# Attention's weights loaded and split every third tile of the first expert stage; pool 0's stores and two transposes in another order

## The chip, the cores and the metric

The kernel runs on one core of a Trainium2 chip. The metric is the time of one execution on the device in microseconds; the median of the runs counts. "PE" is TensorE, "DVE" VectorE, "ACT" ScalarE, "POOL" GpSimd and "SP" SyncE, which here only issues transfers and waits.

## What is computed

The input x has 4 batches of 512 tokens with 256 values each, in fp32. Three residual blocks follow one another:

```python
x = x + 0.5 * ffn(layernorm(x))     # 16 experts of width 96, each token to its best 2
x = x + attention(layernorm(x))     # 16 heads, 4 KV heads, head size 128, rotary, causal
x = x + 0.5 * ffn(layernorm(x))     # the same experts
```

The expert of a token is `down(silu(gate(x)) * up(x))`; the two chosen experts' softmax weights are normalised to a sum of 1.

## The kernel before, in words

**Expert stages.** A token's row goes to HBM twice, once per chosen expert, sorted by expert (POOL scatters them with indirect transfers into `xs`). The sorted rows are cut into tiles of 128 rows. The first expert stage has pool 0 (batch 0, 23 tiles, numbers 0 to 22) and pool 1 (batches 1 to 3, 39 tiles, numbers 23 to 61); the second stage has pools 2 (39 tiles) and 3 (23 tiles). In a step `s` of the stage PE does in this order: the gate and up products of tile `s`, the transposes of tile `s+2` (`tile_transposes`, L1702), the register load of the next expert, the down product of tile `s-2` (`down`, L1648), the transpose of the hidden values of tile `s-1` (`h_transpose`, L1716), and what is put `beside` the tiles. ACT does silu(s), the copy of the transposes of `s+2`, the copy of the hidden transposes of `s-1`. DVE does the product with up (L1239) and the eviction of tile `s-2` (`evacuate`, L1245), which also scales each row by its expert's weight.

**SP's order.** SP issues the loads of row tiles (`load_tile`, L776) and the stores of results (`store_tile`, L781) from one list, written out in `tiles` (L783). Ten row tiles fit in the ring of loads (`XR`), eight results in the ring of stores (`RING`). Ahead of load m SP issues all stores below a bound `due`, and a store waits for DVE's eviction of its tile. Ahead of the first load of the second pool, tile 23, `due` is `first.ns - RING`, so the stores up to tile 14 come first. The load itself waits for the scatter of its pool's rows and for the eviction of the tile ten before it.

**Pool 0's results.** When the last store of pool 0 (tile 22) has landed, POOL gathers the results back with eight indirect transfers that add to x of batch 0 (`gather`, L1584): four for the first expert of four groups of 128 tokens, then four for the second, each of which waits for the first of its group. DVE's `first_norm` at pool 1's steps 12 to 15 (steps 35 to 38 of the stage) waits for both and normalises batch 0 for the attention (L1068).

**The attention's weights.** They come in 20 units of 256 KB (`UA`; 12 for the projections, `UQ`, and 8 for the output). ACT issues the load of a unit (`load_unit`, L848), later ACT writes its rounded upper part (`weights`, L853) and DVE the rest (`weights_low`, L1235, one step behind). 18 of them (`LATE`) lie in the first expert stage: unit u is loaded in step 1+2u and split in ACT's step 9+2u. The other two are loaded by SP after the stage. From pool 1's step 25 on (step 48 of the stage), PE does projections of batch 0 beside every second tile (rotary on ACT, DVE and POOL, L976, L1593, L1596); ahead of the first it waits until 18 units are split. The output projection of batch 0 comes after the stage.

Of the kernel before, what the change touches and what calls it, by code (L numbers as in the profile page):

```python
# [57 lines left out]
def program(nc, A, z, ctx):  # L58

    B, S, D, E, F, T, K, G, KV, N = z.B, z.S, z.D, z.E, z.F, z.T, z.K, z.G, z.KV, z.N  # L60
    pools = []
# [10 lines left out]
    def sem(name):  # L72
        return ctx.enter_context(nc.semaphore(name))
# [91 lines left out]
    ys = [nc.dram_tensor(f"ys{q.p}", (q.ns * P, D), F32) for q in pools]  # L165

    RING, XR, FR, GR = 8, 10, 4, 16
    w_in = [sem(f"w_in{n}") for n in range(2)]
    raw_in = [sem(f"raw_in{u}") for u in range(z.UA)]
    x_in = [sem(f"x_in{b}") for b in range(B)]  # L170
# [3 lines left out]
    w_lo = sem("w_lo")  # L174
# [195 lines left out]
    AHEAD = 2  # L370
# [305 lines left out]
    def has_tile(n, at):  # L676
        return pools[2 * n].tiles <= at < pools[2 * n + 1].end
# [21 lines left out]
    LOAD_FROM, SPLIT_FROM, LATE = 1, 9, z.UA - 2  # L699

    def split_at(at):
        u, odd = divmod(at - SPLIT_FROM, 2)
        return u if odd == 0 and 0 <= u < LATE else None

    def load_at(at):
        u, odd = divmod(at - LOAD_FROM, 2)
        return u if odd == 0 and 0 <= u < LATE else None

    def pair(n, j):
# [42 lines left out]
    @block.sync  # L752
    def _(sp):
        def router_constants(q):
            sp.dma_start(ROUTE[q.p]["cf"][:], A["cf"]).then_inc(cf_in, 16)

        def rank_constants(q):
            sp.dma_start(ROUTE[q.p]["cb"][:], A["cb"]).then_inc(cb_in, 16)

        def zero_rows(n):  # L760
            end = pools[n].pairs
            sp.dma_start(xs[n][end:end + P, :], zeros()).then_inc(zero_out[n], 16)

        def load_tile(q, s):
            at = q.tiles + s
            if s == 0:
                sp.wait_ge(begin_done, q.p + 1)
            first = nc.values_load(begin[s:s + 1, q.p:q.p + 1], engines=[mybir.EngineType.SP], min_val=0, max_val=q.pairs,
                                   skip_runtime_bounds_check_because="the table holds the least of that and a place")
            if s == 0:  # L770
                sp.wait_ge(scattered[q.p], 16 * q.nt)
                if q.n == 0:
                    sp.wait_ge(zero_out[q.p], 16)
            if at >= XR:
                sp.wait_ge(y_evac, at - XR + 1)
            sp.dma_start(tile_at(q, at), xs[q.p][bass.ds(first, P), :]).then_inc(xg_in[at % XR], 16)  # L776

        def store_tile(q, s):
            at = q.tiles + s
            sp.wait_ge(y_evac, at + 1)  # L780
            sp.dma_start(ys[q.p][s * P:(s + 1) * P, :], yo(at)).then_inc(y_out[at % RING], 16)  # L781

        def tiles(first, second, then=lambda: None):  # L783


            loads = [(first, s) for s in range(first.ns)] + [(second, s) for s in range(second.ns)]
            out = 0
            for m, (q, s) in enumerate(loads):
                if m == XR:
                    then()  # L790
                due = first.ns - RING if m == first.ns else m - XR + 1
                while out < due:
                    store_tile(*loads[out])
                    out += 1
                load_tile(q, s)
            while out < len(loads):
                store_tile(*loads[out])
                out += 1

        for b in range(B):  # L800
            sp.dma_start(x[:, b], A["x"][b]).then_inc(x_in[b], 16)
            if b == 0:
                sp.dma_start(ident[:], A["ident"]).then_inc(ident_in, 16)
                router_constants(pools[0])
                rank_constants(pools[0])
        sp.wait_ge(zero_set, 1)
        zero_rows(0)
        zero_rows(1)
        gate_up_weights(sp, 0)
        down_weights(sp, 0)  # L810
        sp.dma_start(identb[:], A["identb"]).then_inc(mask_in, 16)
        sp.dma_start(causal[:], A["causal"]).then_inc(mask_in, 16)
        tiles(pools[0], pools[1])
        for r in range(RING):
            sp.wait_ge(y_out[r], stored(last_in(r, NFIRST)))
        for u in range(LATE, z.UA):
            sp.dma_start(unit(u)[2], A["wattn"][u]).then_inc(raw_in[u], 16)
        sp.wait_ge(proj_done, projected(0))
        router_constants(pools[2])
        sp.wait_ge(proj_done, projected(1))  # L820
        rank_constants(pools[2])
        sp.wait_ge(proj_done, projected(KV - 1))
        gate_up_weights(sp, 1)
        sp.wait_ge(pv_done, (B - 1) * PB + tiles_before(LAST_GROUP))
        down_weights(sp, 1)
        sp.wait_ge(wo_done, (G // 2) * ((B - 1) * UB + 2 * T))
        def last_constants():
            sp.wait_ge(pt_done, B * PB)
            router_constants(pools[3])
            rank_constants(pools[3])  # L830

        tiles(pools[2], pools[3], last_constants)
        for b in range(B - 1):
            sp.wait_ge(gadd_done, 2 * T * (b + 1))
            sp.dma_start(A["out"][b], x[:, b]).then_inc(out_done, 16)
        for t in range(T):
            sp.wait_ge(gadd_done, 2 * T * (B - 1) + 2 * (t + 1))
            sp.dma_start(A["out"][B - 1][:, t], x[:, B - 1, t]).then_inc(out_done, 16)
        sp.wait_ge(out_done, 16 * (B - 1 + T))
# [806 lines left out]
    def _(pe):  # L1646
# [79 lines left out]
        def beside(q, i):  # L1726
            if q.p == 1 and i - q.ns in BESIDE["pe"]:
                do(0, BESIDE["pe"][i - q.ns])
            elif q.p == 1 and i == 22:
                pe.wait_ge(axn_done, 2)  # L1730
                for kk in range(K):
                    for t in range(T):
                        ins = nc.tensor.transpose(ps[:, A0BANKS[kk], t * P:(t + 1) * P],
                                                  a0_row(t)[:, kk * P:(kk + 1) * P], ident[:])
                ins.then_inc(a0T_done, 1)
            elif q.p == 1 and 0 <= i - 25 < 2 * (G + 3) and (i - 25) % 2 == 0:
                if i == 25:
                    pe.wait_ge(w_lo, LATE)
                    pe.wait_ge(ax_hi, K)
                    pe.wait_ge(ax_lo, K)  # L1740
                r = (i - 25) // 2
                task(0, -1, FIRST[r], counts=first_counts(r))
            elif q.p == 2 and i == 0:
                project(B - 1, UB - 1, 0)
                project(B - 1, UB - 1, 1)
            elif q.p == 2 and i in (6, 7):
                logit_transposes(pools[3], i - 6)
            elif q.p == 2 and i in (8, 9):
                logits(pools[3], i - 8)
            elif q.p == 2 and i == 17:  # L1750
                ranks(pools[3])

        def experts(n):


            e = {}

            def load_expert(at):
                q = pool_of(at)
                if at == q.tiles:  # L1760
                    pe.wait_ge(tab_done, q.p + 1)
                e[at] = expert_of(q, at - q.tiles)

            load_expert(pools[2 * n].tiles)
            for q, i, at in steps(n):
                if has_tile(n, at):
                    gate_up(q, at, e[at])
                if has_tile(n, at + 2) and (n == 0 or i + 2 >= AHEAD or q.p == 3):
                    tile_transposes(pool_of(at + 2), at + 2)
                if has_tile(n, at) and has_tile(n, at + 1):  # L1770
                    load_expert(at + 1)
                if has_tile(n, at - 2):
                    down(q, at - 2, e[at - 2])
                if has_tile(n, at - 1):
                    h_transpose(at - 1)
                beside(q, i)


# [87 lines left out]
        def project(b, k, half):  # L1866
            g = (k // T) % KV
            pe.wait_ge(a_lo, b * UB + k + 1)
            if b == 0 and k == 0 and half == 0:
                pe.wait_ge(y_evac, NFIRST)  # L1870
            elif wo_bank(b, k, half) == JBANK and k == LAST_GROUP:
                pe.wait_ge(proj_act, projected(KV - 1))
                pe.wait_ge(proj_dve, G + 2 + JB[2] * (B - 1) + sum(n >= 0 and n != VCOL and u < LAST_GROUP for u, n in order))
            elif b == B - 1 and LAST_GROUP < k and wo_bank(b, k, half) != OBANK:
                pe.wait_ge(xadd_done, G * (b * UB + k - 1) + 2 * half + 2)
            elif wo_bank(b, k, half) == WBANK:
                pe.wait_ge(xadd_done, G * (b * UB + k) + 2 * half)
# [106 lines left out]
```

## Time and profile before

| what | value |
| --- | --- |
| runs, median (lowest to highest) | 946.1 us (941.15 to 946.1), 3 runs |
| profiled execution, its own time | 946.93 us |
| its span in the trace | 944.9 us |
| mean granted TensorE clock | 0.95 |
| instructions | 16806 |

The span is the time from the first to the last recorded instruction of the profiled execution; its own time is 2.0 us more. The granted clock is given as a share of the higher of TensorE's two levels, 1.2 and 2.4 GHz, so 0.50 in a stretch means the lower one throughout. Times of instructions in the rows further down count from the start of the span, and in brackets stands the idle time of the engine just before, with what ended it.

### The profile page before, as it was taken

What the parts mean: (1) busy time and instruction counts of PE and PEld (TensorE: products, weight loads), DVE (VectorE), ACT (ScalarE), POOL (GpSimd) and SP (SyncE); (2) the same over time, 40 slices, a digit from 0 to 9 for tenths busy, and PEclk for the clock granted to TensorE, in tenths of its full rate; (3) what the DMA queues carried; (4) which work ended last, traced back from release to release, by engine and by line L of the source; (5) the groups of instructions that cost most, each with busy time, mean ns of one, the idle gap of its engine ahead of it and who ended that gap; (6) DMA issues with size and microseconds to landing.
All of it is one profiled execution on the core that took longest, in us unless ns stands there. A gap on an engine that the chain in (4) does not pass through costs nothing.

```text
span 944.9 us, 16806 instructions
## 1 busy us (share of the span) xinstructions
PE 816.3 (86%) x4840; PEld 689.0 (73%) x4840; DVE 646.9 (68%) x1580; ACT 573.5 (61%) x1538; POOL 451.1 (48%) x410
## 2 busy tenths in 40 slices
PE   4657989889999999999999999999988779989390
PEld 3646878668878888887888887887876667868270
DVE  5814665558887778788878887866699557554163
ACT  3314756677777787776777776885665535545140
POOL 1471232396465684584675553643335840030623
PEclk9967989999999999999999999998999989999696
DMA  9356984211000100010000000000000551466454
GB/s 300 119 178 182 269 222 128 68 34 24 1 1 13 17 13 6 7 18 2 6 13 7 2 1 1 2 1 6 2 1 17 194 154 35 134 186 180 144 156 150
DMA packets 52952, 70.73 MB, mean 75 GB/s; under 512 B 7552, under 2 KB 44672, under 8 KB 52480
## 3 DMA queue, kind: packets, MB, share of 16 engines
q1 hardware_dynamic: 40768, 47.61, 16.4%
q0 software_dynamic: 9216, 16.82, 7.2%
q10 hardware_dynamic: 2880, 5.24, 1.9%
q8 instruction: 42, 0.69, 0.3%
q14 instruction: 46, 0.38, 0.1%
HBM read 42.61 MB, written 27.03 MB: 74 GB/s over the span
## 4 chain that ended last, share of the span: by engine, by line
PE 55%; issue 14%; DVE 11%; POOL 9%; ACT 4%; another core or an unknown queue 3%; DMA 2%; ACTq 0%; DVEq 0%; POOLq 0%
PE ps L1648 45%; PE ps L1846 4%; POOL sb_ropeB L1593 2%; PE ps L1702 2%; POOL sb_xf L1596 2%; POOL sb_x L1584 1%; DVE sb_x L1444 1%; POOL xs L1565 1%; POOL xs L1558 1%; PE ps L1716 1%; PE ps L1665 1%; POOL sb_wF L1604 1%; DVE sb_wF L1424 1%; DVE sb_wA_raw L1245 1%
## 5 line engine op out<-in xcount | busy, mean ns | idle before, releaser
L1648 PE MATMUL ps<-sb_wF 128*128 128x512 f32 (+2 forms) x1056 | 281.6, 389 | 20.7 <-issue 6.0
L1648 PEld LDWEIGHTS ps<-sb_wF 128*128 128x128 f32 x1056 | 171.4, 193 | 34.9 <-DVE sb_wF L1424 8.8
L1593 POOL TENSOR_TENSOR sb_ropeB<-sb_ropeB,sb_sin 128x512 f32<-128x512 f32 x80 | 107.8, 1348 | 147.7 <-ACT sb_ropeB L965 147.3
L985 ACT ACTIVATE sb_prob<-ps,sb_nmax 128x128 f32<-128x128 f32 (+3 forms) x256 | 134.5, 527 | 62.4 <-DVE sb_nmax L1417 61.2
L1648 PE MATMUL ps<-sb_wF,sb_wA 128*128 128x512 f32 x576 | 156.0, 406 | 5.9 <-ACT sb_ropeB L965 4.5
L1417 DVE TENSOR_REDUCE sb_nmax<-ps 128x1 f32<-128x128 f32 (+3 forms) x256 | 121.4, 482 | 50.2 <-PE ps L1648 46.5
L1424 DVE TENSOR_TENSOR sb_wF<-ps,sb_wF 128x512 fp32r<-128x512 f32 x160 | 109.3, 683 | 43.6 <-ACT sb_wF L994 37.0
L1444 DVE SCALAR_TENSOR_TENSOR sb_x<-ps,sb_rinv,sb_x 128x256 f32<-128x256 f32 x256 | 122.4, 478 | 17.5 <-PE ps L1648 8.5
L1604 POOL TENSOR_TENSOR sb_wF<-sb_xf,sb_wF 128x384 fp32r<-128x384 f32 (+1 forms) x75 | 84.3, 1124 | 97.9 <-ACT sb_wF L977 97.8
L1648 PE MATMUL ps<-sb_wF_raw,sb_hT 96*128 x248 | 86.7, 433 | 44.1 <-ACT sb_hT L897 19.2
L1648 PEld LDWEIGHTS ps<-sb_wF,sb_wA 128*128 128x128 f32 x576 | 103.2, 190 | 26.8 <-ACT sb_ropeB L965 5.6
L1648 PE MATMUL ps<-sb_wA,sb_wF 128*128 128x256 f32 x768 | 116.2, 288 | 4.1 <-DVE sb_x L1444 2.2
L994 ACT ACTIVATE sb_wF<-ps 128x512 fp32r<-128x512 f32 x160 | 95.6, 597 | 38.7 <-PE ps L1846 30.3
L1648 PEld LDWEIGHTS ps<-sb_wA,sb_wF 128*128 128x128 f32 x768 | 107.4, 191 | 14.6 <-issue 4.0
L1596 POOL TENSOR_TENSOR sb_xf<-sb_xf,sb_ropeB 128x512 f32<-128x512 f32 x80 | 104.8, 1310 | 6.3
L1846 PE MATMUL ps<-sb_ident,sb_prob 128*128 128x128 f32 x640 | 97.9, 275 | 3.3 <-ACT sb_prob L985 3.2
L1239 DVE TENSOR_TENSOR sb_sg<-sb_sg,ps 128x96 f32<-128x96 f32 x124 | 31.2, 252 | 83.5 <-ACT sb_sg L891 54.6
L1846 PEld LDWEIGHTS ps<-sb_ident,sb_prob 128*128 128x128 f32 x640 | 76.4, 142 | 15.2 <-ACT sb_prob L985 3.7
L964 ACT ACTIVATE sb_ropeB<-ps 64x512 f32<-64x512 f32 x80 | 47.6, 595 | 54.1 <-DVE sb_xf L1401 52.2
L1648 PEld LDWEIGHTS ps<-sb_wF_raw,sb_hT 96*128 96x128 f32 x248 | 39.9, 202 | 53.9 <-issue 51.5
L891 ACT ACTIVATE sb_sg<-ps 128x96 f32<-128x96 f32 x124 | 30.8, 249 | 75.1 <-PE ps L1648 46.6
L1584 POOL DMA_INDIRECT sb_x<-ys,sb_pos x32 | 51.4, 1607 | 51.8 <-DMA ys<-sb_wA_raw 46.1
(203 smaller groups left out, 1346.9 us busy)
## 6 DMA issues: line engine op xcount, KB each, us to landing
ys<-sb_wA_raw SPq DMA_DIRECT2D x124, 128.0 KB
sb_wF_raw<-xs SPq DMA_DIRECT2D x44, 128.5 KB
sb_wA_raw<-xs SPq DMA_DIRECT2D x44, 128.5 KB
sb_work<-xs SPq DMA_DIRECT2D x36, 128.5 KB
sb_wA_raw<-in_wattn ACTq DMA_DIRECT2D x18, 256.0 KB, 4.0
sb_wF_raw<-in_wgu SPq DMA_DIRECT2D x4, 768.0 KB, 10.9
sb_wF_raw<-in_wdn SPq DMA_DIRECT2D x4, 768.0 KB, 17.1
sb_wA_raw<-in_wgu SPq DMA_DIRECT2D x4, 768.0 KB
```

The source lines that it names most:

```text
L964: nc.scalar.activation(ropeB[0:HP, slot], ps[HP:P, bank], ACT.Copy, scale=scale)
L985: nc.scalar.activation(prob[k % 2][:, h, 0:(i + 1) * P], ps[:, bank_of((k * G + h) % (UB * G)), 0:(i + 1) * P], ACT.Exp, bias=nmax[:, k % ...
L994: nc.scalar.activation(pT_at(tb, 0), ps[:, TBANK + tb % 2], ACT.Copy).then_inc(pt_hi, 1)
L1417: nc.vector.tensor_reduce(nmax[:, k % 2, h:h + 1], ps[:, bank_of((k * G + h) % (UB * G)), 0:(i + 1) * P], AX_X, ALU.max, negate=True).then ...
L1424: nc.vector.tensor_tensor(pT_at(tb, 1), ps[:, TBANK + tb % 2], pT_at(tb, 0).bitcast(F32), ALU.subtract).then_inc(pt_lo, 1)
L1444: nc.vector.scalar_tensor_tensor(x[:, b, i], ps[:, wo_bank(b, k, h // 2), at:at + D], rinv[:, k % 4, h:h + 1], x[:, b, i], ALU.mult, ALU.a ...
L1584: nc.gpsimd.indirect_dma_start(out=x[:, t // T, t % T], out_offset=None, in_=ys[q.p][:], in_offset=where, compute_op=ALU.add).then_inc(acc ...
L1593: nc.gpsimd.tensor_tensor(ropeB[:, slot], ropeB[:, slot], sin[:], ALU.mult).then_inc(rope_mul, 1)
L1596: nc.gpsimd.tensor_tensor(xf[:, slot], xf[:, slot], ropeB[:, slot], ALU.add).then_inc(rope_sum, 1)
L1604: nc.gpsimd.tensor_tensor(lo[:, part], xf[:, rope_slot(col), part], hi[:, part].bitcast(F32), ALU.subtract)\
L1648: return nc.tensor.matmul(out, lhsT, rhs, start=start, stop=stop)
L1846: ins = nc.tensor.transpose(ps[:, TBANK + tb % 2, h * P:(h + 1) * P], prob[k % 2][:, h, j * P:(j + 1) * P], ident[:])
```

## The change

It has four parts. First, the loads and splits of the attention's weights in the first expert stage come every third step (loads in steps 1, 4, ... 52, splits in steps 9, 12, ... 60 on ACT and one later on DVE). Second, the condition ahead of the first projection beside pool 1's tiles is 12 split units, not 18; the output projection of batch 0 now waits for 18. Third, in the first expert stage SP issues the stores up to tile 17 ahead of the load of tile 23, not up to tile 14 (`LEAD` is 5; the second stage keeps `RING`, which is 8). Fourth, PE does the transposes of tiles 23 and 24, in steps 21 and 22, behind the down product and the hidden transposes of the step. ACT's order is as before.

```diff
+    LEAD = 5
...
     def split_at(at):
-        u, odd = divmod(at - SPLIT_FROM, 2)
+        u, odd = divmod(at - SPLIT_FROM, 3)
         return u if odd == 0 and 0 <= u < LATE else None
 
     def load_at(at):
-        u, odd = divmod(at - LOAD_FROM, 2)
+        u, odd = divmod(at - LOAD_FROM, 3)
         return u if odd == 0 and 0 <= u < LATE else None
...
-        def tiles(first, second, then=lambda: None):
+        def tiles(first, second, kept, then=lambda: None):
...
-                due = first.ns - RING if m == first.ns else m - XR + 1
+                due = first.ns - kept if m == first.ns else m - XR + 1
...
-        tiles(pools[0], pools[1])
+        tiles(pools[0], pools[1], LEAD)
...
-        tiles(pools[2], pools[3], last_constants)
+        tiles(pools[2], pools[3], RING, last_constants)
...
                 if i == 25:
-                    pe.wait_ge(w_lo, LATE)
+                    pe.wait_ge(w_lo, z.UQ)
...
-                if has_tile(n, at + 2) and (n == 0 or i + 2 >= AHEAD or q.p == 3):
+                late = n == 0 and at + 2 in (pools[1].tiles, pools[1].tiles + 1)
+                if has_tile(n, at + 2) and not late and (n == 0 or i + 2 >= AHEAD or q.p == 3):
                     tile_transposes(pool_of(at + 2), at + 2)
...
                 if has_tile(n, at - 1):
                     h_transpose(at - 1)
+                if late:
+                    tile_transposes(pools[1], at + 2)
...
             if b == 0 and k == 0 and half == 0:
+                pe.wait_ge(w_lo, LATE)
                 pe.wait_ge(y_evac, NFIRST)
```

## Rows read from the trace of the kernel before

**Rows 1.** The page, part 1: busy time of each engine.

```profile
PE 816.3 (86%) x4840; PEld 689.0 (73%) x4840; DVE 646.9 (68%) x1580; ACT 573.5 (61%) x1538; POOL 451.1 (48%) x410
```

**Rows 2.** Busy time by stretch: us; PE, PEld, DVE, ACT, POOL; clock, DMA share, GB/s.

```profile
50.00:78.00 28.00, 13.10 (x44) 10.13 (x42) 2.95 (x8) 3.25 (x11) 20.61 (x30) 0.56 0.52 170
...
100.00:123.00 23.00, 23.00 (x141) 20.31 (x141) 16.00 (x40) 16.42 (x56) 9.39 (x6) 1.00 0.97 271
...
120.00:127.00 7.00, 5.23 (x33) 4.46 (x31) 2.37 (x6) 4.23 (x14) 5.91 (x4) 1.00 1.11 306
...
187.00:198.00 11.00, 8.27 (x47) 6.56 (x47) 4.39 (x10) 5.64 (x18) 10.34 (x8) 1.00 0.34 72
```

**Rows 3.** Line L1245 by stretch: us, DVE busy (evictions), clock, DMA share, GB/s.

```profile
50.00:78.00 28.00, 1.94 (x4) 0.56 0.52 170
82.80:123.40 40.60, 13.54 (x28) 1.00 0.90 258
123.40:135.20 11.80, 1.92 (x4) 0.71 0.86 232
157.00:178.00 21.00, 4.31 (x9) 1.00 0.26 82
876.00:897.00 21.00, 1.07 (x3) 0.63 0.50 147
```

**Rows 4.** SP's waits: who ended them, us in all, times, longest.

```profile
SPq L776 <- DMA xs<-sb_wF_raw,sb_toO: 10.3, 1, 10.3
```

**Rows 5.** SP's timeline: start, us, line, transfer, how many.

```profile
39.02 5.24 SPq L776 DMA_DIRECT2D sb_wF_raw<-xs  x7
...
94.45 1.13 SPq L781 DMA_DIRECT2D ys<-sb_wA_raw  x2
96.27 1.16 SPq L776 DMA_DIRECT2D sb_wF_raw<-xs  x2
...
107.06 0.36 SPq L781 DMA_DIRECT2D ys<-sb_wA_raw  x1
```

**Rows 6.** DVE's timeline.

```profile
99.16 0.48 DVE L1245 TENSOR_SCALAR sb_wA_raw<-ps,sb_work 128x256 f32<-128x256 f32 x1 [0.18 <-PE ps L1648]
...
127.04 0.43 DVE L1068 BATCH_NORM_STATS2 sb_stats<-sb_x 128x6 f32<-128x256 f32 x1 [3.75 <-DMA sb_x<-ys,sb_pos]
```

**Rows 7.** PE's timeline.

```profile
41.08 0.69 PE L1702 MATMUL ps<-sb_ident,sb_wF_raw 128*128 128x128 f32 x2 [1.27 <-DMA sb_wF_raw<-xs]
...
102.03 0.81 PE L1648 MATMUL ps<-sb_wF_raw,sb_xT 128*128 x4
...
128.28 1.22 PE L1648 MATMUL ps<-sb_wF_raw,sb_hT 96*128 x2 [3.04 <-DVE sb_wA_raw L1245]
...
167.83 0.69 PE L1648 MATMUL ps<-sb_wF_raw,sb_hT 96*128 x2 [0.39 <-DVE sb_wA_raw L1245]
...
186.98 0.62 PE L1648 MATMUL ps<-sb_wF 128*128 128x256 f32 x3 [1.87 <-ACT sb_prob L985]
```

**Rows 8.** Line L848 (loads of attention weights) in 94 to 125, and their landing.

```profile
L848 ACTq DMA_DIRECT2D sb_wA_raw<-in_wattn x10: 334/335/362, 96.3 to 122.9; - x10
...
DMA to landing us min/median/max: 3.9/4.1/4.5
```

**Rows 9.** The chain of waits in 94 to 136: start, us, what.

```profile
112.08 1.62 POOL sb_x L1584
...
120.06 6.95 DMA sb_x<-ys,sb_pos
```

**Rows 10.** Line L1584 (gathers) in 184 to 198: issue to landing.

```profile
DMA to landing us min/median/max: 3.9/4.0/4.2
```

**Rows 11.** Line L1584 in 112 to 127: who waited for it, us, times.

```profile
  DVE sb_stats L1068: 4.7, 3
```

**Rows 12.** Lines L853 and L1235 (the splits): durations in ns, first and last start.

```profile
L853 ACT ACTIVATE sb_wA<-sb_wA_raw x20: 617/618/625, 84.7 to 231.1; 128x512 fp32r<-128x512 f32 x20
...
L1235 DVE TENSOR_TENSOR sb_wA<-sb_wA_raw,sb_wA x20: 679/681/1574, 86.3 to 236.8; 128x512 fp32r<-128x512 f32 x20
```

**Rows 13.** ACT's timeline.

```profile
167.38 0.31 ACT L976 ACTIVATE sb_wF_raw<-sb_xf 128x128 f32<-128x128 f32 x1 [0.50 <-POOL sb_xf L1596]
```

## The prediction, made before the change was run

> **What bounds the kernel now.** I read the page's busy shares first, then busy time by stretch, then one line's count by stretch, then the queues around the change, and last the chain of waits. [rows 1] PE is busy 86% of the span, so a change beside PE is worth only what PE idles, or what it runs at half clock, for its sake. [rows 2] shows where that is: in 100 to 123 us PE is busy all 23.00 us at granted clock 1.00, and in 50 to 78 only 13.10 of 28.00 at 0.56. The pace is read from the evictions of the expert tiles (L1245, one a tile) [rows 3]: 28 in 40.60 us from 82.8, which is 1.45 us a tile (single tiles lie 1.48 apart); 4 in the 28 us before; 4 in the 11.80 us from 123.4 to 135.2, twice what four tiles need; and 9 in the 21 us from 157. These are the four places where a change of queues and loads can matter.
>
> **What it removes: a wait of SP for rows?** The title's wait would be SP's, for pool 1's rows, ahead of the load of tile 23. [rows 4] In the list of SP's waits the rows' scatter ends one wait, 10.3 us; it is pool 0's, for the seven loads that start at 39.02 follow it [rows 5]. Tile 23's load goes out at 96.27, some 0.7 us behind the stores of tiles 13 and 14 (94.45, 1.13 us for two) [rows 5]. So the stall that stores could be put ahead of is absent from this run; the new order adds a wait. I give it nothing as a gain.
>
> **The added wait for tile 17's eviction.** SP must now issue stores 15, 16 and 17 before load 23. Tile 17 is evicted at 99.16 for 0.48 [rows 6], so its store goes at about 99.7, and load 23 some 1.0 behind it (0.33 for the store, 0.7 as above), at 100.7 and not 96.27. Behind SP nothing else is queued but loads 24 to 27, each free to go (their buffers were evicted long before), 0.8 us apart. Who waits is PE. Before, it transposes the tile ahead of a down and an h-transpose and starts the next gate-up at 102.03 [rows 7]. With the transposes last, in the 0.2 ahead of that gate-up, it is ready for the rows at about 101.8. They land 2.06 us after the issue in an empty queue (39.02 to the transposes at 41.08) [rows 5, 7]; the other bound is the 4.1 us of a 256 KB weight load in the busy stretch [rows 8]. That is 102.8 to 104.8: a PE stall of 1.0 to 3.0. I take 1.5, nearer the low end, as a row tile is about half as large as a weight load and the weight loads fall to two thirds; **+1.5**. ScalarE still copies tile 23's transposes ahead of h-copy 20, so down 20 may wait up to 0.3; that lies inside the bounds. Were the old order of PE kept, the wait would hold down 19 and the h-transpose too; their 0.6 us are the cover that the moved transposes give. Store 22 slips behind loads 23 to 27 on SP: 99.7 + 1.0 + 5 x 0.75, then stores 18 to 21 with a load between, gives about 109.3 where it was 107.06 [rows 5], +2.2.
>
> **The gathers of pool 0.** POOL starts them when store 22 has landed: 107.06 to 112.08 [rows 5, 9], 5.02. The fifth (second expert of the first token group) is issued at 120.06 and takes 6.95 to land [rows 9]; until then DVE's normalisation idles 3.75, to 127.04 [rows 6], and PE, whose down waits for DVE's eviction, 3.04, to 128.28 [rows 7]. The clock then falls, and the stretch's 11.80 us hold four evictions, which at 1.48 take 5.9 [rows 3]: 5.9 lost, 3.04 of it idle and 2.9 at half clock or in smaller waits.
> With the change, the weight loads in this stretch are two thirds. They were 10 in 94 to 125 [rows 8], 2.6 MB in 31 us, about 85 GB/s of the 306 GB/s in 120 to 127 [rows 2]; a third less is some 28 GB/s, a tenth of the traffic. The same kind of gather landed in 4.0 at DMA share 0.34 and in 6.95 at 1.11 [rows 2, 9, 10]. A straight line between them would say 6.5 at share 1.0; but two points don't give the shape, and it is the load issued at 122.9, the last of the ten, that goes from the very time in which the fifth gather is under way [rows 8], so I take the middle, 5.5, with 4.0 and 6.95 as bounds. Start of the gathers: 112.08 + 2.2, less 0.5 for a faster store, 113.8; fifth issued 8.0 later, 121.8; landed 127.3. DVE is ready for it at 123.3 + 1.5 = 124.8. Wait 2.5, PE idle 1.8 (0.7 less, as before). An idle PE of 1.87 at 185.1 to 186.98 [rows 7] left the clock at 1.00 [rows 2], so I keep it up; 0.9 for the gathers behind it (DVE's three waits for gathers are 4.7 in all, the first of them 3.75) [rows 11, 6] makes a loss of 2.7 where 5.9 was: **-3.2**.
>
> **The splits, moved later.** 18 splits of 0.618 on ScalarE and 0.681 on DVE [rows 12] change places. Between tiles 6 and 33 PE sets the pace with DVE and ScalarE at about 70% [rows 2], so six fewer of them there bring nothing, and the early ones cost nothing. The same work falls on steps 48 to 61, from 157 on, where the pace is one of ScalarE and POOL handing the rotary work to each other: ScalarE waits 0.50 for POOL at 167.38 [rows 13], and PE 0.39 for an eviction at 167.83 [rows 7]. Nine tiles take 21 us [rows 3]. ScalarE's slack there takes most splits; where the split stands ahead of the rotary copy (steps 51 and 57) it delays POOL by its 0.618 less the wait, 0.1 to 0.6; DVE's, ahead of an eviction, cost PE about 0.3 at steps 52, 58 and 61. Bounds 0 (all in idle time) and 2.5 (two of ScalarE's at 0.618 and two of DVE's at 0.681 in full); I take **+1.0**. The projection's earlier condition (12 splits, the last on DVE in step 43, ahead of step 48) and the later one (18, done before the output projection) are met early; if the splits ran late, PE would stop there.
>
> **The loads in the slow stretch, 50 to 78.** Loads there fall from three or four to two or three. Four evictions in 28 us are not the loads' doing by the nearest row: 876 to 897 has three evictions in 21 us at clock 0.63 while POOL gathers, with no weight load at all [rows 3]. I take 0; bounds: 5.9 gained (four more tiles in the stretch) and one tile, 1.5, lost.
>
> **Sum.** 1.5 - 3.2 + 1.0 = -0.7 on the profiled execution, 946.9 (span 944.9 and 2.0 around it): 946.2. That execution stands 0.8 above the median of the runs, 946.1, so the forecast is **945.4**. The bounds of the terms: stall 1.0 to 3.0, gathers -4.7 (landing 4.0: wait 1.0, PE idle 0.3, loss 1.2) to +0.7 (landing as before, wait 4.5), last stretch 0 to 2.5; taken at their likelier halves the forecast's own range is 943 to 948.
>
> **Rivals.** (B) The gathers land no sooner. SP issues a store and a load for each tile, two in 1.48 us, so the gather shares the engines with two other queues whether the weight loads come every second tile or every third, and lands in 6.95 again. Then the gain of 3.2 is gone: +1.5 + 1.0 = +2.5, **948.6**. For it: share 1.11 falls only to about 1.0. Against: in the stretch with share 0.34 the landing was 4.0. The Trainium skill's page "DMA: Bandwidth & Descriptors" (section "Queues, rings and completion order") says the same as a rule: a DMA engine takes turns, packet by packet, between the queues that have work; by it the time would be this rival's, and whether the turn is by queue no run here shows.
> (C) Slower: tile 23's rows land late, and PE's stall drops the clock. At a landing of 4.1 PE idles 3.0, just the idle that ended in half clock at 128.28 [rows 7]; price 2.9, as there, beside 1.5 more stall. With the gathers' loss between 2.7 and 5.9 (4.3 in the middle, as the queue is then as full as before): -0.7 + 1.5 + 2.9 + 1.6 = +5.3, **951.4**. It decides where PE idles over 2 to 3 us at 101.8, so a landing later than about 103.8 to 104.8. For it: a DMA share of 0.97 from 100 on [rows 2]. Against: a row tile is small, and six loads are gone by then.
> (D) Faster: the loads do hold up the slow stretch, and three or four more tiles are done by 78: 4.4 to 5.9, -5.2 in the middle and -0.7: -5.9, **940.2**. For it: DMA share 0.52 there [rows 2]; against: 876 to 897.
>
> **How the numbers follow.** Forecast 0.42, B 0.21, C 0.15, D 0.22. A measurement of this kernel tells 0.5%, 4.7 us, from no change: below 941.4 is faster, above 950.8 slower. Faster: most of D (0.18) and the forecast's low end (0.06), 0.24. Slower: C's larger part (0.11) and B's upper end (0.04), 0.15. Same: 0.61. The range from 940.0 to 951.5 takes the forecast, B, over half of C and over half of D, some 0.82.
>
> **What would show it.** In the changed profile: load 23 at about 100.7 with the store of tile 17 just ahead; an idle PE of 1 to 3 us at the transposes near 102, clock 1.00 behind it (C: 0.5); DVE's wait ahead of its normalisation at 2.5 (B: 3.7 or more), clock above 0.9 in the next 10 us (B: 0.7); four evictions in 50 to 78 (D: seven or eight); the tiles of 157 to 178 slower by about 1 us in all. The prediction is wrong if SP is seen waiting for pool 1's rows ahead of load 23, if the rows land later than 105, or if the stretch to 78 moves by more than two tiles.

## The result, and the profile after

The changed kernel takes 951.99 us in the median (948.41 to 953.85, 17 runs), the kernel before 946.0 on the same chips (938.42 to 948.41, 17 runs). The ratio is 1.0069 with a 95% interval of 1.0052 to 1.0086: slower by 5 to 8 us, where the forecast was 0.7 us faster. The profiled execution after took 950.83 us (span 949.0), 3.9 more than the one before.

The first page line after shows that PE has the same work and a longer span, as [rows 1]:

```profile
PE 816.5 (86%) x4840; PEld 688.5 (73%) x4840; DVE 648.9 (68%) x1580; ACT 573.7 (60%) x1538; POOL 450.3 (47%) x410
```

All line numbers behind L165 are two to five higher than before. The evictions (now L1247) by stretch, columns as in [rows 3]:

```profile
50.00:78.00 28.00, 1.85 (x4) 0.56 0.47 154
...
83.80:103.50 19.70, 6.73 (x14) 1.00 0.67 197
103.50:107.30 3.80, 0.04 (x1) 1.00 0.58 162
107.30:110.80 3.50, 0.48 (x1) 0.51 0.75 195
110.80:129.90 19.10, 6.29 (x13) 1.00 0.88 232
129.90:138.90 9.00, 2.40 (x5) 1.00 1.03 294
```

There is a new hole. Where the kernel before evicted a tile every 1.48 us from 82.8 to 123.4 [rows 3], almost nothing is evicted from 103.5 to 107.3, and then the clock is at half for 3.5 us. In return the gathers' stretch (from 129.9) keeps its clock and evicts five tiles in 9.0 us.

The chain of waits in 98 to 113 names the hole (start, us, what):

```profile
100.10 0.49 DVE sb_wA_raw L1247
100.61 0.32 SPq L783
...
101.50 4.64 DMA sb_wF_raw<-xs
106.19 0.44 PE ps L1704 x2
```

Tile 17 is evicted, SP stores it, loads tile 23, and the rows take 4.64 us to land. The timeline of PE, at that place and in the last stretch before the attention:

```profile
106.19 0.44 PE L1704 MATMUL ps<-sb_ident,sb_wF_raw 128*128 128x128 f32 x2 [3.06 <-DMA sb_wF_raw<-xs]
106.47 0.82 PE L1650 MATMUL ps<-sb_wF_raw,sb_xT 128*128 x4
107.36 1.22 PE L1650 MATMUL ps<-sb_wF_raw,sb_hT 96*128 x2
...
166.97 0.69 PE L1650 MATMUL ps<-sb_wF_raw,sb_hT 96*128 x2 [2.30 <-DVE sb_wA_raw L1247]
...
181.90 0.69 PE L1650 MATMUL ps<-sb_wF_raw,sb_hT 96*128 x2 [1.54 <-DVE sb_wA_raw L1247]
```

PE idles 3.06 for the rows; the two products at 107.36 take 1.22, as at 128.28 in [rows 7], where the clock had fallen too, and 0.69 where it is up (166.97). Two more idles, 2.30 and 1.54, are new in the last stretch. The timeline of DVE shows what is ahead of them, and the end of the gathers' first wait:

```profile
130.98 0.43 DVE L1070 BATCH_NORM_STATS2 sb_stats<-sb_x 128x6 f32<-128x256 f32 x1 [1.10 <-DMA sb_x<-ys,sb_pos]
...
162.66 1.02 DVE L1237 TENSOR_TENSOR sb_wA<-sb_wA_raw,sb_wA 128x512 fp32r<-128x512 f32 x1
163.60 1.75 DVE L1410 TENSOR_TENSOR sb_wF<-sb_xf,sb_wF 128x512 fp32r<-128x512 f32 x1
...
178.47 1.04 DVE L1237 TENSOR_TENSOR sb_wA<-sb_wA_raw,sb_wA 128x512 fp32r<-128x512 f32 x1
179.43 1.62 DVE L1410 TENSOR_TENSOR sb_wF<-sb_xf,sb_wF 128x384 fp32r<-128x384 f32 x1
```

DVE's wait for the gathers fell from 3.75 [rows 6] to 1.10. Each of the two idles in the last stretch stands behind a split (L1237) and a rotary subtraction (L1410). POOL's timeline has the first gather at 116.56 and the fifth at 124.04, and its own rotary work beside DVE's at 161.86 and 163.21:

```profile
116.56 1.62 POOL L1586 DMA_INDIRECT sb_x<-ys,sb_pos  x1 [40.47 <-issue]
...
124.04 1.93 POOL L1586 DMA_INDIRECT sb_x<-ys,sb_pos  x1 [0.30 <-issue]
...
161.86 1.27 POOL L1595 TENSOR_TENSOR sb_ropeB<-sb_ropeB,sb_sin 128x512 f32<-128x512 f32 x1 [2.67 <-ACT sb_ropeB L967]
163.21 1.60 POOL L1598 TENSOR_TENSOR sb_xf<-sb_xf,sb_ropeB 128x512 f32<-128x512 f32 x1
```

To compare kernels, the table takes the starts of the first stage's evictions from each trace (tile n is the n-th start, from 0) and gives the time between some of them. The idle at the transposes of tile 23 lies in 19 to 23, the gathers in 33 to 38, the last stretch in 38 to 61. "Ratio" is that of the timed runs to the kernel before on the same chip, with its 95% interval; it is empty where there is only the profiled execution.

| kernel | tiles 19 to 23 | 33 to 38 | 38 to 61 | 6 to 61 | ratio |
| --- | --- | --- | --- | --- | --- |
| before | 5.91 | 13.36 | 47.89 | 101.19 | 1 |
| before, second profile | 5.91 | 11.25 | 47.92 | 99.07 | |
| changed | 11.28 | 8.99 | 49.83 | 104.38 | 1.0069 [1.0052, 1.0086] |
| changed, second profile | 11.96 | 9.10 | 49.82 | 105.44 | |
| e1 LEAD 8 | 6.47 | 9.25 | 51.32 | 101.04 | 1.0024 [1.0002, 1.0047] |
| e2 every second tile | 11.22 | 11.31 | 47.95 | 104.56 | 1.0046 [1.0024, 1.0068] |
| e3 LEAD 6 | 8.06 | 12.34 | 49.82 | 104.38 | 1.0031 [1.0008, 1.0053] |
| e4 PE kept busy | 9.31 | 8.92 | 51.39 | 103.65 | 1.0045 [1.0023, 1.0068] |
| e5 spacing only | 5.92 | 9.64 | 51.38 | 101.18 | 1.0029 [1.0005, 1.0054] |
| e6 old transposes | 6.74 | 9.30 | 51.47 | 105.33 | |
| e7 DVE's splits moved | 9.48 | 8.90 | 48.18 | 100.93 | 1.0022 [1.0001, 1.0044] |
| e8 two series | 5.91 | 11.31 | 48.34 | 99.96 | 1.0000 [0.9977, 1.0023] |
| e9 e5 with DVE's splits moved | 5.91 | 14.37 | 48.13 | 103.48 | 1.0004 [0.9976, 1.0033] |
| e10 no load near tile 23 | 7.71 | 13.56 | 49.83 | 105.66 | 1.0081 [1.0046, 1.0116] |
| e13 loads a step later | 5.91 | 11.25 | 48.35 | 99.65 | |
| e14 loads a step earlier | 5.92 | 10.97 | 48.15 | 99.62 | |
| e15 no load at the gathers | 5.92 | 10.46 | 48.37 | 99.39 | 0.9987 [0.9962, 1.0013] |
| e16 loads after the gathers | 5.91 | 10.47 | 49.13 | 99.86 | 0.9986 [0.9963, 1.0008] |

With two profiles of each, the stage from tile 6 to 61 is (104.38 + 105.44 - 101.19 - 99.07) / 2 = 4.8 us longer: 5.7 at tile 23, 1.9 in the last stretch, 3.3 given back at the gathers, the rest between. That is most of the 6.0 between the medians; what is left over, about 1, no experiment assigns.

### The profile page after: what moved, and what is told of

It reads as the page before. It is cut to its first block, busy times and chain, and to the rows that moved or that the text cites. A ratio compares the mean times of both kernels' runs of the same rounds, so it can differ in the third digit from the quotient of the medians.

```text
span 949.0 us, 16806 instructions
## 1 busy us (share of the span) xinstructions
PE 816.5 (86%) x4840; PEld 688.5 (73%) x4840; DVE 648.9 (68%) x1580; ACT 573.7 (60%) x1538; POOL 450.3 (47%) x410
## 4 chain that ended last, share of the span: by engine, by line
PE 58%; issue 15%; DVE 10%; POOL 8%; ACT 4%; DMA 3%; SPq 0%; DVEq 0%; ACTq 0%; another core or an unknown queue 0%; POOLq 0%
PE ps L1650 48%; PE ps L1851 4%; PE ps L1704 2%; POOL sb_x L1586 2%; DVE sb_x L1446 1%; POOL xs L1567 1%; POOL sb_ropeB L1595 1%; POOL xs L1560 1%; PE ps L1718 1%; POOL sb_xf L1598 1%; PE ps L1667 1%; DVE sb_wA_raw L1247 1%; POOL sb_wF L1606 1%; DVE sb_wF L1426 1%; DVE sb_nmax L1419 1%
## 6 DMA issues: line engine op xcount, KB each, us to landing
sb_wF_raw<-in_wgu SPq DMA_DIRECT2D x4, 768.0 KB, 10.3
```

## The experiments

### The order of SP alone: e1, e3 and e6

LEAD back to 8, and to 6, all else as in the changed kernel; and the late transposes alone taken back.

```diff
-    LEAD = 5
+    LEAD = 8        # e1; 6 in e3
```

```diff
-                late = n == 0 and at + 2 in (pools[1].tiles, pools[1].tiles + 1)
+                late = False        # e6
```

> LEAD 8 again: the stores up to tile 14 ahead of the load of tile 23, as before the change; loads and splits every third tile and the late transposes stay. Theory S (the wait for tile 17's eviction makes PE stall 3.05 us at the transposes of tile 23 and run 3.4 us at half clock, 5.4 us in all): the stall is gone and clock 1.00 from 84 to the gathers; the gathers' loss rises again from about 1.6 to 2 to 4 us, so 2 to 5 us faster than the changed kernel, 947 to 950. Rival T (the spacing of loads and splits costs the time, the stall only shifts it): within 1 us of the changed kernel, 951 to 953.

> LEAD 6: SP waits for the eviction of tile 16, one tile of 1.48 us earlier, ahead of load 23; all else as in the changed kernel. Theory S: load 23 goes 1.5 us earlier, PE idles 1.6 and not 3.05 there, and its clock stays at 1.00, as it did behind an idle 1.87 us at 185 in the kernel before; 3 to 4 us faster than the changed kernel, 948 to 949. If the clock falls all the same, 1.5 us faster, 950.5. Rival T: within 0.5 us, 952.

> The changed kernel with PE's old order: the transposes of tiles 23 and 24 ahead of the down and the hidden transposes of the step. Theory: the wait for tile 23's rows starts 0.6 us earlier on PE and holds down 19 and the hidden transposes too, so PE idles about 3.7 us there; tiles 19 to 23 take as long as in the changed kernel, 11.3, within 0.7, with tile 19 itself later. If the late order were the cause of the stall: tiles 19 to 23 near 6.

In e1 the hole is gone (11.28 to 6.47), PE is busy 11.90 of 12.00 us in the stretch with the clock at 1.00, as its busy time by stretch shows (columns as in [rows 2]), and the ratio falls from 1.0069 to 1.0024, with intervals that lie apart:

```profile
100.00:112.00 12.00, 11.90 (x72) 10.06 (x71) 7.53 (x19) 7.57 (x27) 0.00 (x0) 1.00 0.81 240
```

Rival T, by which the stall was only a shift, falls. The gathers' loss, expected to rise again, did not (9.25 beside 8.99). The 0.55 that stays (6.47 against 5.92 in e5, which differs in the transposes alone) is the price of the late transposes without any stall: ACT copies tile 23 ahead of h-copy 20, and that copy now comes later, twice.

In e3 the wait moves to another tile. Load 23 goes at 99.59, 0.2 us ahead of a weight load, and PE does its transposes at 102.53 without waiting, where an idle of 1.6 was expected. The rows of tile 25, two loads behind it, come late instead: PE idles 0.80 for them, to 106.12. Tiles 19 to 23 take 8.06, with the clock kept. The ratio of 1.0031 is 3.6 us under the changed kernel, as expected, though the two intervals just touch; in its profile the gathers cost 12.34, so the stages don't add up to that.

e6 came out another way than expected. PE idles 2.32 in front of the transposes, not 3.7, for the rows landed at 104.04, 3.1 us behind their issue at 100.92 (4.64 in the changed kernel). Tile 19 is held too, so the wait lies ahead of the counted stretch. From tile 6 to 23 e6 takes 29.8 us, the changed kernel 30.5 and 31.7. So the late transposes are not the cause of the stall; whether they shorten it, one profile doesn't tell.

### Why the rows land late: e10

```diff
+        early = {12: 4, 13: 5, 15: 6, 16: 7}
+        if 10 < at < 25:
+            return early.get(at)
         u, odd = divmod(at - LOAD_FROM, 3)
```

> The changed kernel with the weight loads of steps 13 to 22 issued in steps 12, 13, 15 and 16, so that no weight load goes out in steps 17 to 24; splits as in the changed kernel. If the contention with a weight load makes tile 23's rows land late (4.64 us against 2.06 in an empty queue): they land in 2.1 to 2.8, PE idles about 1 us and not 3.05, tiles 19 to 23 take about 8 us (11.3), clock 1.00, and the time falls by about 3 us to 949. If the late issue is all of it: PE idles 2.5 us or more, no faster.

The timelines of SP and PE in this kernel:

```profile
100.80 3.35 SPq L781 DMA_DIRECT2D sb_wF_raw<-xs  x4
...
102.92 0.44 PE L1707 MATMUL ps<-sb_ident,sb_wF_raw 128*128 128x128 f32 x2 [0.49 <-DMA sb_wF_raw<-xs]
```

PE starts 2.12 us behind the issue, the 2.06 of the empty queue [rows 5, 7] nearly, and idles 0.49 where it idled 3.06. So here the late issue alone costs half a microsecond. What is gone is the weight load that ACT issues in the changed kernel 1.3 us ahead of the rows; in ACT's timeline of that kernel it is this line:

```profile
100.22 0.33 ACTq L850 DMA_DIRECT2D sb_wA_raw<-in_wattn  x1
```

That this load makes the rows late is what e10 speaks for, but its cost is not a fixed one. By the chain of waits the rows took 4.64 and 4.66 in the two profiles of the changed kernel, 4.91 in e2, 4.38 in e7 and only 3.08 in e6, each with a weight load 1.3 us ahead. And in e10, with none near, the next tile's rows still took 3.55 and held PE for 0.31. Tiles 19 to 23 fell from 11.28 to 7.71. The time did not fall (1.0081): in this profile DVE waits 5.25 for the first gather, and 33 to 38 takes 13.56. So e10 speaks by its trace alone, and not by its time.

### The clock behind the stall: e4 and e7

```diff
                 if late:
+                    if at + 2 == pools[1].tiles:
+                        for r in range(26):
+                            nc.tensor.transpose(x_at(at + 2)[:, 0:P], ident[:], ident[:])
                     tile_transposes(
```

> 26 extra transposes of the identity (0.11 us each at full clock, 2.9 us in all) by PE ahead of the transposes of tile 23, into the bank that these overwrite: PE is busy in most of its stall, the rows come no sooner. Theory S with a clock that falls for the idle time: granted clock 1.00 from 84 to the gathers, the loss at tiles 20 to 23 falls from 5.4 to about 3.1, 2.3 us faster than the changed kernel, 949.7. If the clock's fall has another cause than PE's idle time: no faster, 952.

PE's timeline has the extra transposes (L1782); busy time by stretch has the clock behind them:

```profile
102.25 3.00 PE L1782 MATMUL ps<-sb_ident 128*128 128x128 f32 x26
```

```profile
101.50:112.00 10.50, 10.40 (x71) 9.21 (x71) 4.09 (x11) 4.96 (x17) 0.00 (x0) 1.00 0.75 217
```

PE loses as many microseconds (3.00) as it idled before, and the clock stays at 1.00: 9.31 and not 11.28 or 11.96, and a ratio 0.0024 lower, 2.3 us, though the intervals overlap. By the stages the half clock behind the stall is worth 2.0 to 2.7 us. That it comes from PE's idle time fits, but is not shown by one profile of e4, as idle time of nearly this length doesn't always bring it: it did behind 3.06, 3.08 and 3.32 us (e2). In e7, made for another end, PE idles 2.79 at the same place and keeps its clock:

```profile
106.35 0.44 PE L1709 MATMUL ps<-sb_ident,sb_wF_raw 128*128 128x128 f32 x2 [2.79 <-DMA sb_wF_raw<-xs]
```

```profile
103.00:114.00 11.00, 8.13 (x48) 6.70 (x48) 4.78 (x12) 5.05 (x19) 0.00 (x0) 1.00 0.74 206
```

### Spacing and splits: e2, e5, e7 and e9

e2 divides by 2 again in both functions. e5 is the changed kernel with LEAD 8 and `late = False`. e7 moves DVE's splits of steps 52 and 58, and e9 is e5 with that move.

```diff
-                if n == 0 and split_at(at - 1) is not None:
-                    weights_low(split_at(at - 1))
+                if n == 0 and low_at(at) is not None:
+                    weights_low(low_at(at))
...
+    def low_at(at):
+        if at >= 48:
+            return None if at % 2 == 0 else split_at(at - 1) if split_at(at - 1) is not None else split_at(at - 2)
+        return split_at(at - 1)
```

> Loads and splits every second tile again; LEAD 5, the late transposes and the two conditions on split units stay. Theory S: the stall at tile 23 stays (3 us or more, with the clock at 0.5 after it) and only the 2.2 us of the last stretch before the attention (157 to 178) come back, so 948.5 to 951. Rival T: most of the 6 us come back, 945 to 947.

> Of the change only the loads and splits every third tile and the two conditions stay; LEAD 8 and PE's old order of transposes. Theory S with the price of the late transposes seen in the first runs (0.56 us from tile 19 to 23 where there is no stall): tiles 19 to 23 take 5.9 us, tiles 33 to 38 some 9 (13.4 before the change), tiles 38 to 61 49.8 to 51.4 (47.9 before); 0 to 1 us faster than the kernel before, so about 946. Rival T (spacing costs the whole 6 us): 950 or more.

> The changed kernel with DVE's splits of steps 52 and 58 one step later, in steps that hold no rotary work of DVE. Theory: in the changed kernel these two splits stand ahead of DVE's rotary subtraction and the next eviction, and PE idles 2.29 and 1.53 us for it; both idles go, tiles 38 to 61 take 47.5 to 48.3 us (49.8), and the time falls by about 2 us to 950. If the splits' number in that stretch is the cost and not their place: no change, 49.8 and 952.

> Loads and splits every third tile with the two conditions, LEAD 8, PE's old order, and DVE's splits of steps 52 and 58 one step later: the change without its three costs. Theory S by stages: tiles 19 to 23 in 5.9 us, 33 to 38 in 9 to 9.6 (13.4 before), 38 to 61 in 48.2 (47.9); 3 us under the kernel before, ratio 0.997. If the gathers' wait in the kernel before is mostly shorter than in its one profile (11 us for tiles 33 to 38): 1 to 2 us under it, 0.998 to 0.999. Rival T (the spacing itself costs 2 to 3 us): ratio 1.002 or more.

e2 keeps the stall (11.22) and gives back the last stretch (47.95), as theory S had it; the ratio is 1.0046. e7 hits its numbers in the last stretch: 48.18 and no idle of PE over 0.7 us there. So the place of two splits was 1.65 of the 1.9 us that this stretch had lost. The ratio, 1.0022, is 4.4 us lower where 2 was expected; the clock kept at tile 23 (9.48) is a part of that in its profile. DVE's timeline in e7 shows the split behind the subtraction and the eviction:

```profile
160.95 1.02 DVE L1415 TENSOR_TENSOR sb_wF<-sb_xf,sb_wF 128x512 fp32r<-128x512 f32 x1
...
162.84 0.48 DVE L1252 TENSOR_SCALAR sb_wA_raw<-ps,sb_wF_raw 128x256 f32<-128x256 f32 x1
163.24 0.68 DVE L1242 TENSOR_TENSOR sb_wA<-sb_wA_raw,sb_wA 128x512 fp32r<-128x512 f32 x1
```

Here the subtraction takes 1.02 and the split 0.68. In the changed kernel the same two took 1.75 and 1.02, beside POOL's multiplication at 161.86 and its addition at 163.21. In e7 POOL is at work beside the subtraction too (from 160.15 and 161.50) and is done when the split starts. So a split of 0.68, put ahead of the subtraction, made 1.02 + 1.75 us of DVE out of 1.02, and PE waited for it. The Trainium skill states such a rule (the page "SBUF — State Buffer", section "Who interferes with whom"): a VectorE instruction with two inputs in SBUF contends with a GpSimd instruction that reads SBUF. The rows agree in place and sign, 1.02 for 0.68 and 1.75 for 1.02; that this rule is the mechanism no run here separates.

e5 is 1.0029 where about 1.000 was expected, e9 1.0004 where 0.997 was. Their last stretches are as expected. In e9 what failed is the gathers' term, next: 14.37 where 9 to 9.6 was expected. In e5 that term came nearly as expected (9.64), and the 2.7 us that its ratio stands above the kernel before stay in part unexplained.

### The gathers: e8, e9, e11 to e16

e11 and e12 are the kernel before and the changed kernel once more. e8 (LEAD 8, old order) loads units 0 to 11 every third step and the rest every second from step 38. e13 and e14 are e9 with `LOAD_FROM` 2 and 0. e15 and e16 (LEAD 8, old order) load no unit between step 22 and step 34 or 37; e15 in short:

```diff
     def load_at(at):
+        if at >= 34:
+            u, odd = divmod(at - 34, 2)
+            return 8 + u if odd == 0 and 8 + u < LATE else None
         u, odd = divmod(at - LOAD_FROM, 3)
-        return u if odd == 0 and 0 <= u < LATE else None
+        return u if odd == 0 and 0 <= u < 8 else None
```

> The kernel before once more, for a second profile. If its one profile is typical: tiles 33 to 38 take 13 us or more, with the clock at 0.5 behind the wait for the gathers. If the gathers' loss varies from run to run: 9 to 12 us.

> The changed kernel once more, for a second profile. If its stall is a matter of the order and not of one run: PE idles 2.5 to 3.5 us at the transposes of tile 23, tiles 19 to 23 take 9.5 (clock kept) to 11.5 us (clock fallen), and 38 to 61 take 49.8 to 51.4 us.

> A version meant to keep only the gain: LEAD 8 and the old order of transposes; units 0 to 11 loaded every third step (1 to 34) and split 7 steps later, units 12 to 17 loaded every second step from 38 and split from 44 to 54, DVE's part in odd steps. Expected: tiles 19 to 23 in 5.9 us, 33 to 38 in about 9, 38 to 61 in 48: some 4 us under the kernel before, 942 to 943. If the gathers' wait is not a matter of the weight loads: tiles 33 to 38 in 11 to 13 us, 945 to 946.

> The kernel of loads every third tile, LEAD 8, old order and DVE's splits in odd steps, with all weight loads one step later (2, 5, ... 23, 26, ... 53). Theory Q (in the profiles so far the gathers start 3.2 to 3.4 us behind store 22 where the next weight load goes out 1.0 us or more behind that store, and 4.9 to 5.6 us where it goes out within 0.8 us of it): the load of step 26 goes out some 2.5 us behind the store, the gathers start 3.2 to 3.6 us behind it and tiles 33 to 38 take about 9 us. Rival R (the store's landing has nothing to do with which load follows it): any start from 3.2 to 5.6.

> The same with all weight loads one step earlier than in the changed kernel (0, 3, ... 24, 27, ... 51). Theory Q: the load of step 24 goes out at or up to 0.5 us ahead of store 22, so the gathers start 4.9 to 5.6 us behind the store, and tiles 33 to 38 take 12 to 14 us. Rival R: any start from 3.2 to 5.6.

> LEAD 8 and the old order; units 0 to 7 loaded in steps 1 to 22 as in the changed kernel and split from 9 to 30, units 8 to 17 loaded every second step from 34 to 52 and split from 38 to 56, DVE's part in odd steps: no weight load goes out from the store of tile 20 to the fifth gather. If the weight loads set the gathers' wait: the gathers start 3.3 us behind store 22, the fifth lands in 4 to 5.5 us (6.1 to 7.3 in all profiles so far), DVE waits under 0.5 us, tiles 33 to 38 take 8.0 to 8.7 us, 38 to 61 about 48.5; some 3 us under the kernel before, ratio 0.997. If the tile loads and stores alone set it: tiles 33 to 38 in 9 to 13 us, ratio 0.999 to 1.002.

> As the version without weight loads at the gathers, but units 8 to 11 are loaded in steps 37 to 40 and split in 41 to 44, units 12 to 17 loaded every second step from 42 to 52 and split from 46 to 56: the loads of steps 34 and 36, which went out beside the last gathers (122.1 and 125.0, a wait of 2.44 us for the sixth gather), come later. If the weight loads set the gathers' wait: tiles 33 to 38 in 8 to 9 us (10.5), the rest as there, 1 to 2 us under it, ratio 0.996 to 0.998 to the kernel before. If the tile loads and stores set it: 10 to 11 us again, ratio 0.999.

The kernel before, profiled again, lost less at its gathers: DVE waits 3.59, nearly as long as in [rows 6], but the clock stays up, so 33 to 38 take 11.25 and not 13.36:

```profile
126.91 0.43 DVE L1068 BATCH_NORM_STATS2 sb_stats<-sb_x 128x6 f32<-128x256 f32 x1 [3.59 <-DMA sb_x<-ys,sb_pos]
```

```profile
123.00:136.00 13.00, 9.55 (x58) 8.10 (x57) 7.78 (x26) 6.67 (x23) 4.61 (x4) 1.00 0.92 247
```

The changed kernel's stall stood in its second profile as well (3.08 idle, 11.96). e9, with a third fewer loads and no stall, lost more than any other; its DVE and chain:

```profile
127.06 0.43 DVE L1075 BATCH_NORM_STATS2 sb_stats<-sb_x 128x6 f32<-128x256 f32 x1 [4.71 <-DMA sb_x<-ys,sb_pos]
```

```profile
112.00 2.10 POOL sb_x L1591
...
119.96 7.08 DMA sb_x<-ys,sb_pos
```

In all kernels with weight loads there, the fifth gather took 6.1 to 7.3 us from issue to DVE's start, whatever the spacing. What varies is how soon the first gather starts behind store 22: 5.0 us in [rows 5, 9], 3.2 in the changed kernel (113.38 to 116.56), 5.5 in e9. Theory Q, that the weight load next behind the store decides it, fell: e13, with that load well behind, started at 3.95 where 3.2 to 3.6 was expected, and e14 at 4.6 where 4.9 to 5.6 was. What sets the start stays open. e8, meant to keep only the gain, had 11.31 at the gathers where 9 was expected, and a ratio of 1.0000. With no weight load near (e15) the fifth gather lands sooner, DVE waits 0.59, but then 2.44 and 1.37 for the next two, and tiles 33 to 38 take 10.46 where 8.0 to 8.7 was expected:

```profile
124.49 0.43 DVE L1076 BATCH_NORM_STATS2 sb_stats<-sb_x 128x6 f32<-128x256 f32 x1 [0.59 <-DMA sb_x<-ys,sb_pos]
...
127.90 0.43 DVE L1076 BATCH_NORM_STATS2 sb_stats<-sb_x 128x6 f32<-128x256 f32 x1 [2.44 <-DMA sb_x<-ys,sb_pos]
```

e16 takes the two loads beside these away, and the stretch takes as long, 10.47. Its DMA share from 110 to 123, with no weight load in it, is still 0.88:

```profile
110.00:123.00 13.00, 13.00 (x81) 11.45 (x81) 8.07 (x21) 8.48 (x29) 8.24 (x5) 1.00 0.88 213
```

So tile loads, stores and the gathers themselves fill most of the engines' time, and the weight loads are the smaller part. e15 and e16 have the lowest ratios, 0.9987 and 0.9986, but both intervals hold 1: no version is shown to beat the kernel before.

## Why the prediction was wrong, step by step

- **No wait for rows to remove.** Held: after the change, too, the list of SP's waits ends one wait by the rows' scatter, 10.3 us, pool 0's.
- **The stall at tile 23, the step that failed.** The order was as worked out: store 17 at 100.61, load 23 0.9 behind it. The size was not. The text took 1.5 us, "nearer the low end, as a row tile is about half as large as a weight load and the weight loads fall to two thirds". Fewer loads do not help a transfer that meets one, and this one met the load issued 1.3 us ahead of it: 4.64 us, and 4.66 in the second profile, above the upper bound of 4.1. That bound was the median of the weight loads in [rows 8]; their longest took 4.5. PE had the rows at 106.19, past the 105 that the text named as a sign of being wrong. The idle was 3.06, and the clock fell, which the sum had left out. Tiles 19 to 23 cost 5.4 and 6.1 us more, not 1.5.
- **ACT's order, put inside those bounds,** costs 0.55 of it, nearly two times the 0.3 of the text's upper value.
- **The gathers.** The size was near (-4.4 between the first profiles, -3.3 over two of each; -3.2 forecast), by another mechanism, so the size was luck. The loss of 5.9 before, too, was that of one profile; the second lost some 2 less. The fifth gather did not land in 5.5: 124.04 to 130.98 is 6.94, as before. The gathers started 3.2 behind store 22, not 4.5. Nor does it follow from the spacing of the loads alone: e9 has the spacing and lost it all, e3 most of it.
- **The last stretch.** +1.0 forecast, +1.9 measured with the clock kept, +3.4 to 3.6 where it fell (e1, e4 to e6). Steps 52 and 58 were named, at 0.3 each; they were nearly all of it, 2.30 and 1.54 of idle PE, and 1.65 of the 1.9 came back when e7 moved them. There the split itself took 1.02 and not 0.68, and the subtraction behind it 1.75 and not 1.02, both beside POOL's work.
- **The slow stretch 50 to 78.** Four evictions again, and tile 6 between 80.6 and 84.4 us in all traces with no order by spacing: the 0 held, rival D fell.
- **Rival B** had the gather's landing right and its conclusion wrong. **Rival C** was the case: the place, an idle of 3.0, the half clock and 951.4 beside 951.99. Two of its terms were off in opposite directions: the gathers' loss was 1.6 and not 4.3, the last stretch 0.9 more. They make up for each other only in part, so the near total is in part luck. It had 0.15 because the landing's upper bound was argued down, though the row with a weight load in flight was the one that resembled the place.

## What to carry to other kernels

Before a transfer is moved to a later issue, look at what is on the queues in that microsecond, not at their mean load: a transfer that goes out just ahead of it can double its landing (2.12 us without one, 3.1 to 4.9 with). A wait of PE of 2 to 3 us, where PE sets the pace, has two prices, its length and perhaps half clock behind it, so carry both. An operation that moves into a tuned stretch is priced by what stands behind it on its engine and what runs beside it there, not by its own length.

## What was not expected of the hardware

The same idle time of PE has two outcomes. Ahead of step 52's down it is 2.30 us in the changed kernel and 2.29 in e4, behind the same instructions; the clock of the 3.4 us behind it, by stretch, first in the changed kernel and then in e4:

```profile
167.00:170.40 3.40, 3.40 (x18) 2.88 (x19) 2.43 (x5) 2.21 (x7) 2.77 (x2) 1.00 0.35 116
```

```profile
164.50:167.90 3.40, 3.40 (x11) 2.82 (x10) 1.88 (x4) 1.22 (x4) 2.76 (x2) 0.50 0.37 116
```

That is the 49.83 and the 51.39 of the table. All profiles that have this idle fall in two groups in the same way: 49.82 to 49.83 where the clock was kept (e3, e10 and the changed kernel twice), 51.32 to 51.47 where it fell (e1, e4, e5, e6). The idle of 1.87 us from which the prediction kept the clock up is no safe one either: in the second profile of the kernel before, the same idle ends at 184.93, and the 3.4 us from 185.2 run at 0.50.

Elsewhere too executions of one kernel differ: in the kernel before the stretch from 640 to 662 has a mean clock of 0.84 in one profile and 0.92 in the other, and the time from tile 61 to the first eviction of the second stage is 618.2 and 614.3 us. That such steps make the spread of its runs, from 938 to 948 us, fits but is not shown. With this spread no prediction of 1 us can be told from another by the total; the stages tell it.
